# First attention: row maxima of two heads in one VectorE instruction, products on 32-row tiles, small products in the score ring

### What does this kernel compute?

```python
q = (xn @ Wq).reshape(B, N, H, D).transpose(0, 2, 1, 3)     # B=2, N=512, H=16, D=8
k = (xn @ Wk).reshape(B, N, H, D).transpose(0, 2, 1, 3)
v = (xn @ Wv).reshape(B, N, H, D).transpose(0, 2, 1, 3)
q = q * cos + rotate_half(q) * sin
k = k * cos + rotate_half(k) * sin
attn = jnp.einsum('bhnd,bhmd->bhnm', q, k) * scale
attn = jax.nn.softmax(attn, axis=-1)
out = jnp.einsum('bhnm,bhmd->bhnd', attn, v)
```

### Which lines change?

The product for the maxima becomes `max_pair`: for two heads it contracts over each head's own 32 rows only (a 32-row tile of the array each), into two neighbouring banks, and one VectorE instruction reduces both banks (128 x 2 x 512) to two columns. Four banks (3 to 6) hold two such pairs. The value products move to bank 7; the transposes of the maxima and the spread sums (but the last) take their turn as slots in the score ring, banks 0 to 2 (`slots`, `take_slot`). ScalarE's `m_row` comes after exponential 10 of a group of 16 rather than after 8, and `invert` after 14 of 32 rather than after 13. The unbounded second attention shares the code and is not run here.

```diff
@@ -219,12 +219,36 @@
 
             return prob[:, e % NPROB, :]
 
+        slots = []
+        for e in range(NE):
+            if e == 0:
+                slots.append(("turn", 0))
+            slots.append(("score", e))
+            if e % 16 == 9 and e // 16 + 1 < NG:
+                slots.append(("turn", e // 16 + 1))
+            if e % 32 == 13 and e >= 32:
+                slots.append(("spread", e // 32 - 1))
+        slot_of = {use: n for n, use in enumerate(slots)}
+
+        def slot_bank(kind, n):
+
+            return slot_of[kind, n] % BANKS
+
+        def score_bank(v, e):
+            return e % (2 * BANKS) if v == BOUNDED else slot_bank("score", e)
+
         def out_bank(v, r):
 
-            return 6 + r % 2 if v == BOUNDED else 6
+            return 6 + r % 2 if v == BOUNDED else 7
 
         def spread_bank(v, r):
-            return 6 + r % 2 if v == BOUNDED else 7
+            if v == BOUNDED:
+                return 6 + r % 2
+            return slot_bank("spread", r) if r < NR - 1 else 2 * BANKS
+
+        def max_bank(p):
+
+            return BANKS + 2 * (p % 2)
 
         def v_cols(i):
 
@@ -433,25 +457,32 @@
                     s = att[v]
                     ring = 2 * BANKS if v == BOUNDED else BANKS
 
-                    def a_block(n):
-
-                        i, qt, j = n // 16, n % 16 // 4, n % 4
-                        if n % 16 == 0:
+                    def take_slot(kind, n):
+
+                        at = slot_of[kind, n] - BANKS
+                        if at >= 0:
+                            last, m = slots[at]
+                            pe.wait_ge(s[{"score": "b_exp", "turn": "m_row", "spread": "o_log"}[last]], m + 1)
+
+                    def max_pair(p):
+
+                        i, qt = p // 8, p % 8 // 2
+                        if p % 8 == 0:
                             pe.wait_ge(s[f"stage{i % RING}"], (1 + HG) * 16 * (i // RING + 1))
-                        if n >= BANKS:
-                            pe.wait_ge(s["a_max"], n - BANKS + 1)
-                        mm(ps[:, BANKS + n % BANKS, :], qg[i % RING][:, qt * P:(qt + 1) * P], kg[i % RING][:, j, :],
-                           start=True, stop=True).then_inc(s["a_score"], 1)
+                        if p >= 2:
+                            pe.wait_ge(s["a_max"], p - 1)
+                        for u in range(2):
+                            j = 2 * (p % 2) + u
+                            rows = slice(SP * j, SP * (j + 1))
+                            mm(ps[:, max_bank(p) + u, :], qg[i % RING][rows, qt * P:(qt + 1) * P],
+                               kg[i % RING][rows, j, :], start=True, stop=True).then_inc(s["a_score"], 1)
 
                     def turn_max(i):
 
                         pe.wait_ge(s["nm_lo"], i + 1)
-                        if i >= 1:
-                            pe.wait_ge(s["m_row"], i)
-                        if i >= 4:
-                            pe.wait_ge(s["o_log"], (i - 2) // 2)
+                        take_slot("turn", i)
                         for qt in range(TT):
-                            last = nc.tensor.transpose(ps[0:2 * HG, 7, qt * P:(qt + 1) * P],
+                            last = nc.tensor.transpose(ps[0:2 * HG, slot_bank("turn", i), qt * P:(qt + 1) * P],
                                                        nmx[i % 2][:, qt, :, :].rearrange("p t j -> p (t j)").bitcast(F32),
                                                        ident)
                         last.then_inc(s["m_turned"], 1)
@@ -464,9 +495,11 @@
                                 pe.wait_ge(s[f"stage{i % RING}"], (1 + HG) * 16 * (i // RING + 1))
                             else:
                                 pe.wait_ge(s[f"mrow_in{i % 2}"], 32 * (i // 2 + 1))
-                        if e >= ring:
+                        if v != BOUNDED:
+                            take_slot("score", e)
+                        elif e >= ring:
                             pe.wait_ge(s["b_exp"], e - ring + 1)
-                        mm(ps[:, e % ring, :], kg[i % RING][:, j, kt * P:(kt + 1) * P], qg[i % RING][:],
+                        mm(ps[:, score_bank(v, e), :], kg[i % RING][:, j, kt * P:(kt + 1) * P], qg[i % RING][:],
                            start=True, stop=True).then_inc(s["b_raw"], 1)
 
                     def values(n):
@@ -506,9 +539,10 @@
                     def spread_sums(r):
 
                         pe.wait_ge(s["o_copied"], r + 1)
-                        if r >= 1:
-                            pe.wait_ge(s["o_log"], r)
-                        pe.wait_ge(s["m_row"], min(2 * r + 4, NG))
+                        if r < NR - 1:
+                            take_slot("spread", r)
+                        else:
+                            pe.wait_ge(s["a_max"], NE // 2)
                         mm(ps[:, spread_bank(v, r), :], wt["sumwide"], osb[r % 2][:],
                            start=True, stop=True).then_inc(s["o_spread"], 1)
 
@@ -517,17 +551,17 @@
                     pe.wait_ge(att[a]["qf"], 4)
                     pe.wait_ge(att[a]["v_ready"], B * TT)
                     if v != BOUNDED:
-                        for n in range(LAG):
-                            if n == 20:
+                        for p in range(LAG // 2):
+                            if p == 10:
                                 turn_max(0)
-                            a_block(n)
+                            max_pair(p)
                     back = 13 if v == BOUNDED else ring + 3
                     for e in range(NE + back - 2):
                         i = e // 16
                         if e < NE:
                             score(e)
-                        if v != BOUNDED and e + LAG < NE:
-                            a_block(e + LAG)
+                        if v != BOUNDED and e % 2 == 0 and e + LAG < NE:
+                            max_pair((e + LAG) // 2)
                         if e >= back and (e - back) % 4 == 0:
                             values((e - back) // 4)
                         if v != BOUNDED and e % 16 == 9 and i + 1 < NG:
@@ -762,21 +796,22 @@
                 def softmax(v):
                     s = att[v]
 
-                    def maximum(n):
-                        i, c = n // 16, n % 16
-                        dv.wait_ge(s["a_score"], n + 1)
-                        dst = mx[i % 2][:, c:c + 1]
-                        bank = ps[:, BANKS + n % BANKS, :]
+                    def maximum(p):
+                        i, c = p // 8, 2 * (p % 8)
+                        dv.wait_ge(s["a_score"], 2 * p + 2)
+                        dst = mx[i % 2][:, c:c + 2]
                         if v == 0:
-                            V.tensor_reduce(dst, bank, AX.X, ALU.max).then_inc(s["a_max"], 1)
+                            V.tensor_reduce(dst, ps[:, max_bank(p):max_bank(p) + 2, :], AX.X, ALU.max).then_inc(s["a_max"], 1)
                         else:
-                            if n >= 2:
-                                dv.wait_ge(s["a_max"], n - 1)
-                            V.tensor_tensor_reduce(junk[n % 2][:], bank, bq_sb[:, c // 4, :], 1.0, -3e38,
-                                                   ALU.add, ALU.max, dst).then_inc(s["a_max"], 1)
-                        if c == 15:
-
-                            dv.wait_ge(s["a_max"], n + 1)
+                            if p >= 1:
+                                dv.wait_ge(s["a_max"], p)
+                            for u in range(2):
+                                last = V.tensor_tensor_reduce(junk[u][:], ps[:, max_bank(p) + u, :], bq_sb[:, c // 4, :], 1.0,
+                                                              -3e38, ALU.add, ALU.max, dst[:, u:u + 1])
+                            last.then_inc(s["a_max"], 1)
+                        if c == 14:
+
+                            dv.wait_ge(s["a_max"], p + 1)
                             if i >= 2:
                                 dv.wait_ge(s["m_turned"], i - 1)
                             m = mx[i % 2][:].rearrange("p (q j) -> p q j", q=TT)
@@ -804,17 +839,18 @@
 
                     def add_bias(e):
 
-                        bank = ps[:, e % BANKS, :]
+                        bank = ps[:, score_bank(v, e), :]
                         dv.wait_ge(s["b_raw"], e + 1)
                         V.tensor_tensor(bank, bank, bk_sb[e % 16 // 4], ALU.add).then_inc(s["b_score"], 1)
 
                     if v != BOUNDED:
-                        for n in range(NE):
-                            maximum(n)
-                            if v == 1 and n >= LAG:
-                                add_bias(n - LAG)
-                            if n % 32 == 16 and n // 32 >= 2:
-                                normalise(n // 32 - 2)
+                        for p in range(NE // 2):
+                            maximum(p)
+                            if v == 1 and 2 * p >= LAG:
+                                add_bias(2 * p - LAG)
```

(11 more changed lines are left out.)

### What does the profiler show before the change?

One profiled execution on the slowest core, in us unless ns is written; L12 is line 12 of the kernel. 1 busy time (PEld: TensorE's weight loads), 2 busy tenths in 40 slices (PEclk: granted clock), 3 DMA queues, 4 the chain that ended last, 5 costly groups with the idle time before them and its releaser, 6 DMA issues.

```text
span 362.7 us, 3988 instructions
## 1 busy us (share of the span) xinstructions
PE 323.1 (89%) x1392; PEld 154.2 (43%) x1395; DVE 229.5 (63%) x320; ACT 228.2 (63%) x352; POOL 24.1 (7%) x23
## 2 busy tenths in 40 slices
PE   7788978885999999999999888883999999997886
PEld 2584523342545455545543333242434444443232
DVE  2493322397997886887894220256799999993201
ACT  4334778522056677678688648277989898882280
POOL 9030113000000000000000000300000000000300
PEclk9978899996599999999999999998799999998999
DMA  7965000016622021022000000006761120000001
GB/s 277 409 239 196 0 1 1 2 43 188 231 60 61 2 59 61 3 60 60 2 4 1 0 0 2 0 13 190 249 186 59 41 66 12 2 0 5 3 2 58
DMA packets 11658, 25.82 MB, mean 71 GB/s; under 512 B 1968, under 2 KB 2096, under 8 KB 11120
## 3 DMA queue, kind: packets, MB, share of 16 engines
q1 hardware_dynamic: 11632, 25.50, 21.1%
HBM read 18.55 MB, written 8.91 MB: 76 GB/s over the span
## 4 chain that ended last, share of the span: by engine, by line
PE 51%; DVE 30%; ACT 10%; issue 4%; DMA 3%; SPq 1%; DVEq 0%; ACTq 0%
DVE prob L837 19%; PE ps L469 10%; PE ps L486 9%; PE ps L443 6%; PE ps L393 5%; PE ps L385 5%; PE ps L369 3%; PE ps L364 3%; DVE mx L771 3%; DMA state<-xT 2%; ACT lnv L999 2%; PE ps L557 2%; ACT rstd L1001 1%; ACT prob L1107 1%; PE ps L454 1%
## 5 line engine op out<-in xcount | busy, mean ns | idle before, releaser
L469 PE MATMUL ps<-qg,kg 128*128 128x512 f32 x256 | 95.6, 441 | 6.5 <-DVE vx L732 5.6
L771 DVE TENSOR_REDUCE mx<-ps 128x1 f32<-128x512 f32 x128 | 79.9, 683 | 16.9 <-PE ps L443 16.8
L1107 ACT ACTIVATE prob<-ps 128x512 f32<-128x512 f32 x128 | 67.3, 598 | 24.6 <-PE ps L469 24.2
L469 PEld LDWEIGHTS ps<-qg,kg 128*128 128x128 f32 x256 | 46.1, 194 | 67.4 <-ACT prob L1107 27.3
L837 DVE TENSOR_TENSOR prob<-prob,bias_k 128x2048 f32<-128x2048 f32 x32 | 70.8, 2278 | 3.6 <-ACT prob L1092 3.6
L486 PE MATMUL ps<-prob,vx 128*32 128x512 f32 x512 | 68.0, 604 | 2.4 <-DVE prob L837 1.0
L1092 ACT ACTIVATE prob<-ps 128x1024 f32<-128x1024 f32 x64 | 62.2, 1031 | 7.8 <-PE ps L469 5.2
L443 PE MATMUL ps<-kg,qg 128*128 128x512 f32 x128 | 55.9, 467 | 6.2 <-DMA kg<-split_k 5.8
L1177 POOL TENSOR_SCALAR state_b<-state,gate_b 128x512 f32<-128x512 f32 x10 | 15.6, 1566 | 317.4 <-DVE state L694 302.7
L443 PEld LDWEIGHTS ps<-kg,qg 128*128 128x128 f32 x128 | 26.4, 209 | 19.0 <-DVE mx L771 8.1
L385 PE MATMUL ps<-xm,weights 128*128 128x512 f32 x44 | 20.9, 608 | 7.6 <-DVE xm L682 5.1
(11 more groups left out here) (152 smaller groups left out, 294.8 us busy)
## 6 DMA issues: line engine op xcount, KB each, us to landing
qg<-split_q SPq DMA_DIRECT2D x16, 256.0 KB, 2.7
kg<-split_k SPq DMA_DIRECT2D x64, 64.0 KB, 2.4
weights<-weights_in SPq DMA_DIRECT2D x1, 2052.0 KB, 15.1
weights<-weights_in SPq DMA_DIRECT2D x1, 1536.0 KB, 9.9
bias_k<-bias_by_key SPq DMA_DIRECT2D x1, 1024.0 KB, 18.7
weights<-bias_by_query SPq DMA_DIRECT2D x1, 1024.0 KB, 4.9
split_q<-rows_q SPq DMA_DIRECT2D x2, 512.0 KB, 7.7
split_k<-rows_k SPq DMA_DIRECT2D x2, 512.0 KB, 8.5
```

The source lines that it names most:

```text
L469: mm(ps[:, e % ring, :], kg[i % RING][:, j, kt * P:(kt + 1) * P], qg[i % RING][:], start=True, stop=True).then_inc(s["b_raw"], 1)
L771: V.tensor_reduce(dst, bank, AX.X, ALU.max).then_inc(s["a_max"], 1)
L1107: A(prob_of(e), ps[:, e % ring, :], ACT.Exp).then_inc(s["b_exp"], 1)
```

### How fast was the old version?

| what | value |
|---|---|
| median time of 3 runs | 363.78 us |
| the profiled execution's own time | 364.67 us |
| its span in the profile | 362.7 us |
| TensorE (PE) busy | 323.1 us, 89% |
| VectorE (DVE) busy | 229.5 us, 63% |
| ScalarE (ACT) busy | 228.2 us, 63% |
| first attention, maximum products (L443) | 86.0 to 184 us, 128 matmuls |
| stretch 131.00 to 157.40 us (32 blocks): PE, DVE, ACT busy | 26.26, 21.32, 19.46 us of 26.40 us, granted clock 1.00 |
| stretch 183.80 to 204.70 us (end of the first attention): PE, DVE, ACT busy | 19.19, 12.23, 16.21 us of 20.90 us, granted clock 1.00 |

### What was expected?

The prediction took TensorE as full where the change acts, with the three-bank score ring's loop limiting the gain. From 363.8 us, - 5 + 2.5 - 0.6 gave 360.7 us, range 355.5 to 365.5.

### Faster or slower?

Run time went up by 2.2%.

The changed kernel takes 370.84 us (median of 4 runs, 370.20 to 374.50) against 363.58 us of the kernel before in the same comparison: a ratio of 1.0216, 95% interval 1.0145 to 1.0287. It is slower by 7.3 us. The profiled execution has a span of 368.7 us.

What follows compares the result with a forecast made beforehand.

Steps and rivals of the forecast that it cites:

- running side by side: Maximum products on TensorE: two on different 32-row strips overlap as column-strip value products do, saving about 0.46 us per period.
- the 23 periods that were to be shortened by 0.2 us each: Between value products: one pair inside the three-bank ring's loop gives 2.83 us, 0.2 us less over about 25 periods, 5 us.
- a change of shape costs over 0.1 us: Slower case, TensorE's array: the loop returns to 3.04 us or more, total about 367 us; slower given 0.17.
- all ring slots: Score ring: seven later transposes and three spread sums make the next score wait, 0.25 us net each, adding 2.5 us.
- The later shift rows: Copied two exponentials later, transfer 1.82 us after issue; land about when the next group's first score wants them.
- The opening's maxima: At the start, 26 maxima become 13 instructions and save perhaps 0.6 us.

### Why was the prediction wrong?

The main cause: the tiled products gave their gain back at once, because between full-width products and products on 32-row tiles TensorE starts the next one 0.43 us after the one before it and not 0.23 us. Four such changes a period cost 0.20 us each, 0.8 us; the period before held 0.2 us of the kind, beside its value products, so 0.6 us are new, more than the 0.46 us that running side by side saves. Over the 23 periods that were to be shortened by 0.2 us each, about 5 us, the kernel lost 2.5 us. The tiles also held back the rise of TensorE's clock, which cost 3.0 us more in the opening.

The prediction said that two products on 32-row strips run side by side, that a pair so costs about 0.23 us, and that the period between value products falls from 3.04 to 2.83 us. Side by side was right: two take 0.50 us together, four take 0.51 us. The price was wrong: a pair holds TensorE for 0.43 us, and the score ahead of it for 0.43 us as well, so the period rose to 3.19 us. Weight loads of the new shape start only with their own matmul; with full-width products (contraction over all 128 rows) they ran during the matmul before. Doubling the changes, by alternating single tiled products with scores, made the period 4.42 us at the full clock; putting all four tiled products together, two changes fewer, made periods of 2.76 us, the same 23 periods 3.2 us shorter at the same clock, and the kernel 4.2 us faster than the changed one. The Trainium skill, in "TensorEngine Tiling (Array Packing)", section "Key Properties", says that a change of tiling mode drains the engine; the trace is in line with it, and puts the price at 0.43 - 0.23 = 0.20 us for each change at the full clock.

The prediction named this as the way to be wrong: if a change of shape costs over 0.1 us, the loop returns to 3.04 us or more and the time is about 367 us. The cost was 0.20 us. It was given too small a chance, and the time was still 4 us too low, above all for want of the next term. The sum itself held no price for a change of shape, though the trace of the kernel before shows one of 0.09 us, from full-width products to value products on 32-column strips (0.32 us from start to start).

A term was missing altogether: the clock. The attention opens with 26 products for maxima while the granted clock is at its half level. With tiled products TensorE was busy for 10.39 of the 16 us from 84 to 100 us, and the clock rose about 10 us later than before, in the stretch 110 to 112 us. With full-width products in the opening alone the clock rose where it had before, the stretch from the first maximum product to the last value products shrank from 124.55 to 121.62 us, all of it before the second value products, and the kernel took 369.03 us.

By stage, from the first maximum product to the last value products, the account is this. The opening ends with the start of the second value products; the loop is the 23 periods from there that hold maximum products; the tail has none. The forecast for the tail is the prediction's term for all ring slots (transposes and spread sums in the score ring), most of which lie in the loop.

| us more than before | opening | loop of 23 periods | tail |
|---|---|---|---|
| forecast | -0.6 | -5 | +2.5 |
| changed kernel | +3.5 | +2.5 | +1.1 |
| full-width products in the opening alone | +0.5 | +2.5 | +1.1 |
| full-width products throughout | +0.5 | +1.6 | +1.1 |
| ring slots alone, products single | 0.0 | -0.2 | +1.2 |

So the tiles cost 3.0 us in the opening, by the clock, and 0.9 us in the loop beyond what the pairs cost at full width. In medians the tiles cost 4.0 us together (370.84 against 366.82 us). The split is from single traces, and waits for transfers that differ from trace to trace shift single periods by up to 0.5 us, so the 0.9 us is the weakest of these numbers.

The ring slots were priced at 0.25 us each, 2.5 us for ten. They cost 1.0 us, and nearly all of it (0.49 and 0.55 us) for the last transpose and the last spread sum in the ring, where no maximum products are left and the ring itself sets the pace; where TensorE was full, the wait was hidden. With the slots alone the kernel took 365.54 us, a ratio of 1.0023 (0.9993 to 1.0052) that is not clear of 1 by itself.

The later shift rows, which the prediction saw landing just as they were wanted, hardly mattered: with the copies at their old places the kernel with the slots took 365.00 and not 365.54 us, and the same time (118.49 and 118.48 us) from first maximum product to last value products; one period of the tail was 0.2 us shorter.

The opening's maxima were to save 0.6 us. Eight paired reductions took 9.14 us where sixteen single ones took 9.66 us, so 0.5 us on VectorE, right in size; the half clock behind it took back more.

What stays open is the cost of pairing at full width, 2.2 us beyond the ring slots (120.71 against 118.48 us for the stretch). In the traces it stands as about 0.5 us in the opening, where a pair of full-width products at the half clock now and then keeps VectorE waiting 0.18 us; as two longer periods, 3.56 us in place of 3.10, with 0.22 us of waiting for a transfer of keys, and 3.41 in place of 3.19; and as 0.02 to 0.10 us in most other periods. It was not tried by itself.

### What carries over to other kernels?

Side-by-side tiles pay only if a whole run of products of one shape stands together: count the changes of shape in the engine's fixed order and price each before counting what the tiles save. A price from a milder change is too low: the column strips of the kernel before showed 0.09 us, the row tiles cost 0.20 us. An engine made lighter while its clock is still low may keep the low clock longer, and then what stands behind pays, here 3.0 us. A buffer moved into a ring that is hidden in the full stretches can show in the tail, so price it there.

### What did the runs show of the hardware that was not expected?

Records without a gap did not bring the clock up: with single tiled products between the scores, TensorE's records cover 26.00 of 26 us from 112 to 138 us, and the granted clock stayed at 0.50; it was 0.57 and 0.52 in the next two stretches of 26 us and 1.00 from 190 to 216 us. Nor did they keep it up: from 216 to 242 and from 242 to 268 us, with 26.00 of 26 us again, it was 0.76 and 0.57. A product behind a change of shape starts later at the half clock too: in that kernel starts are 0.72 us apart there (127.91, 128.63, 129.35 us), against 0.43 us at the full clock.
